# Opening order of a gated attention and feed-forward kernel: loads, products and parts, weight rebuilds, crossings

### What is the reference?

```
x = x + tanh(g_xattn) * xattn(layernorm(x), ctx, ctx)       # 16 heads of 32, Wq Wk Wv Wo 512x512, biases
h = concat([layernorm(x), -layernorm(x)])                   # 1024 wide
h = relu(s0 * (h @ pm1(k0))) * 2                            # k0: 1024 x 2048
h = relu(s1 * (h @ pm1(k1))) * 2                            # k1: 2048 x 2048
x = x + tanh(g_ffn) * (s2 * (h @ pm1(k2)))                  # k2: 2048 x 512
```

### Which lines change?

x and Wq are loaded first, then ctx and Wk; k1's first quarter is loaded without a wait. In FIRST the queries come ahead of the keys, and a product (Q, K, V) and the making of its parts (QP, KP, VP) are separate items, mostly a step apart. The constants from the scalars are made after the second unit's scores instead of ahead of the first; the first group's masked keys are made on VectorE, the others on GpSimd. Layer one's weights (W0) are rebuilt by column quarters instead of row quarters, one in FIRST and three in slots 0, 1 and 3 of chunk 0's feed-forward; the second half of k0 is kept in W1's unused space. T1 of chunk 1 is made after slot 0; its queries are in slots 4, 6, 8 and 10 instead of 1, 3, 5 and 7. SyncE loads k1's third quarter in slot 18 of chunk 0, no longer ahead of the key bounce and the crossings. LATE_WEIGHTS is laid out anew, from slot 6 to 41. The two layer norms have buffers of their own for mean and deviation. From chunk 1's feed-forward on the slots hold what they held.

```diff
-    for g, slot in enumerate((1, 3, 5, 7)):
-        weave(slot, "Q", g)
-        weave(slot, "QS", g)
-    for g, slot in enumerate((3, 5, 13, 17)):
-        weave(slot, "QL", g)
...
-    LOOP_ITEMS = [item for slot in sorted(WEAVE) for _, item in WEAVE[slot]]
-
-    def woven(s, last=False):
-
-        return [(ahead, item) for ahead, item in WEAVE.get(s, ()) if not (last and (ahead == 2 or item[0] == "LOAD"))]
-
-    FIRST = [(0, (kind, n)) for kind, n in (
-        ("CX", 0), ("CX", 1), ("LN", 0), ("LN", 1), ("N1", 0), ("N1", 1), ("K", 0), ("T1", 0), ("T1", 1), ("K", 1),
-        ("K", 2), ("K", 3), ("KM", 0), ("CUT_Q", 0), ("CUT_Q", 1), ("CUT_Q", 2), ("CUT_Q", 3), ("SCALARS", 0),
-        ("KM", 1), ("Q", 0), ("KM", 2), ("V", 0), ("S", 0), ("Q", 1), ("KM", 3))]
-    BETWEEN = {1: [("XB", 0), ("XB", 1)], 2: [("Q", 2)], 4: [("K", 4), ("Q", 3)], 5: [("K", 5), ("CUT_O", 0)],
-               6: [("K", 6), ("CUT_O", 1), ("W0", 0)], 7: [("K", 7), ("CUT_O", 2), ("W0", 1)],
-               8: [("CUT_O", 3), ("W0", 2)], 9: [("W0", 3)]}
+
+
+    QUERIES, QUERIES_0 = {}, {}
+    for woven_in, later in ((QUERIES, 0), (QUERIES_0, 3)):
+        for g in range(G):
+            woven_in.setdefault(1 + 2 * g + later, []).extend([(1, ("Q", g)), (1, ("QS", g))])
+        for g, slot in enumerate((3 + later, 5 + later, 13, 17)):
+            woven_in.setdefault(slot, []).append((1, ("QL", g)))
+    QUERIES_0[0] = [(1, (kind, t)) for kind in ("N1", "T1") for t in range(TT)]
+    LOOP_ITEMS = [item for where in (QUERIES, WEAVE) for slot in sorted(where) for _, item in where[slot]]
+
+    def woven(s, f):
+
+        items = (QUERIES if f else QUERIES_0).get(s, []) + WEAVE.get(s, [])
+        if f == CHUNKS - 2:
+            items = [(ahead, item) for ahead, item in items if ahead == 1 and item[0] != "LOAD"]
+        return items
+
+
+    def first(*items):
+        return [(0, (kind, n)) for kind, n in items]
+
+    FIRST = first(("LN", 0), ("LN", 1), ("N1", 0), ("N1", 1), ("T1", 0), ("T1", 1), ("CQ", 0), ("CQ", 1), ("CX", 0),
+                  ("CQ", 2), ("CQ", 3), ("CX", 1), ("Q", 0), ("Q", 1), ("QP", 0), ("K", 0), ("KP", 0), ("K", 1),
+                  ("QP", 1), ("KM", 0), ("KP", 1), ("KM", 1), ("S", 0))
+    BETWEEN = {0: first(("V", 0)), 1: first(("VP", 0), ("Q", 2), ("K", 2)),
+               2: first(("QP", 2), ("KP", 2), ("KM", 2), ("SCALARS", 0)), 3: first(("Q", 3), ("K", 3), ("XB", 0)),
+               4: first(("QP", 3), ("KP", 3), ("KM", 3), ("XB", 1), ("CO", 0)),
+               5: first(("K", 4), ("CL", 0), ("CO", 1)), 6: first(("KP", 4), ("K", 5), ("CL", 1), ("CO", 2)),
+               7: first(("KP", 5), ("K", 6), ("CL", 2), ("CO", 3)), 8: first(("KP", 6), ("K", 7), ("CL", 3)),
+               9: first(("KP", 7), ("W0", 0))}
     for k in range(U + 2):
-        FIRST += [(0, (kind, k + ahead)) for kind, ahead in (("S", 1), ("EX", 0), ("PV", -2)) if 0 <= k + ahead < U]
-        FIRST += [(0, item) for item in BETWEEN.get(k, ())]
-        FIRST += [(0, ("PT", k - 1))] if 0 <= k - 1 < U else []
-    FIRST += [(0, ("CT", 0)), (0, ("CT", 1))]
-    FIRST += [(1, (kind, t)) for kind in ("LN", "N1", "T1") for t in range(TT)]
-    FIRST += [(0, item) for item in (("WO", 0), ("WO", 1), ("N2", 0), ("N2", 1))]
-    LAST_V = [(0, ("V", 1))]
-    FIRST_PE = FIRST + LAST_V + [(0, ("T2", 0)), (0, ("T2", 1))]
-    FIRST += [(0, ("T2", 0)), (0, ("T2", 1))] + LAST_V
+        FIRST += first(*((kind, k + ahead) for kind, ahead in (("S", 1), ("EX", 0), ("PV", -2)) if 0 <= k + ahead < U))
+        FIRST += BETWEEN.get(k, [])
+        FIRST += first(("PT", k - 1)) if 0 <= k - 1 < U else []
+        FIRST += first(("CT", k - 8)) if k >= 8 else []
+    FIRST += [(1, ("LN", 0)), (1, ("LN", 1))]
+    FIRST += first(("WO", 0), ("WO", 1), ("N2", 0), ("N2", 1), ("V", 1), ("T2", 0), ("T2", 1))
     FIRST_ITEMS = [item for a, item in FIRST if a == 0]
 
-    LATE_WEIGHTS = ({0: (0, 0), 2: (0, 1), 4: (1, 0), 6: (0, 2), 8: (0, 3), 10: (2, 0), 11: (1, 1), 13: (1, 2),
-                     15: (1, 3), 17: (0, 4), 18: (3, 0), 19: (2, 1), 21: (2, 2), 23: (2, 3), 27: (1, 4),
-                     29: (3, 1), 31: (3, 2), 33: (3, 3), 36: (2, 4)}, {9: (3, 4)})
+    FIRST_FFN = {0: ("W0", 1), 1: ("W0", 2), 3: ("W0", 3), 5: ("VP", 1)}
+    LATE_WEIGHTS = ({6: (0, 0), 11: (1, 0), 13: (0, 1), 16: (0, 2), 18: (2, 0), 20: (0, 3), 22: (1, 1), 24: (0, 4),
+                     26: (1, 2), 28: (3, 0), 29: (1, 3), 31: (1, 4), 32: (2, 1), 34: (2, 2), 35: (2, 3), 36: (2, 4),
+                     37: (3, 1), 39: (3, 2), 41: (3, 3)}, {9: (3, 4)})
 
     ON_PE = ("Q", "S", "PV", "WO")
     LOOP_BANK = {item: 5 + n % 3 for n, item in enumerate(i for i in LOOP_ITEMS if i[0] in ON_PE)}
-    KIND_BANKS = {"CX": (6, 7), "K": (6, 7), "Q": (6, 7), "V": (4, 4), "S": (0, 1), "PT": (2, 3), "PV": (4, 5),
-                  "T1": (2, 3), "CT": (2, 3), "WO": (0, 1), "T2": (6, 7)}
+    KIND_BANKS = {"V": (4, 4), "S": (0, 1), "PT": (2, 3), "PV": (4, 5), "T1": (2, 3), "CT": (2, 3), "WO": (0, 1)}
     FIRST_BANK = {item: KIND_BANKS[item[0]][item[1] % 2] for item in FIRST_ITEMS if item[0] in KIND_BANKS}
...
+    FIRST_BANK.update((item, 6 + n % 2)
+                      for n, item in enumerate(i for i in FIRST_ITEMS if i[0] in ("CX", "Q", "K", "T2")))
...
-        k0_b = H0_f[:, KT * D:KT * D + KT * F // 4].bitcast(u8).rearrange("p (k n) -> p k n", k=KT)
...
+        k0_b = W1[:, :, 4].rearrange("p k i n -> p k (i n)").bitcast(u8)
...
+            load(Y_flat, x_v[0], x_loaded)
+            load(Wq_f, by_rows(Wq), wq_in)
             load(ctx_f, ctx.rearrange("(b p) d -> p b d", p=P), ctx_in)
-            load(Y_flat, x_v[0], x_loaded)
             load(Wk_f, by_rows(Wk), wk_in)
-            load(Wq_f, by_rows(Wq), wq_in)
             load(Wv_f, by_rows(Wv), wv_in)
             load(Wo_f, by_rows(Wo), wo_in)
             k0_rows = k0.rearrange("(a k p) n -> a p k n", a=2, p=P)
             load(k0_a.bitcast(u32), k0_rows[0], k0_in)
             load(k0_b.bitcast(u32), k0_rows[1], k0_in)
+            load_k1(sp, 0)
             sp.wait_ge(n1_ready, NT)
             sp.wait_ge(xb_ready, NT)
             load(Y_flat, x_v[1], x_loaded)
-            load_k1(sp, 0)
             load(W2[:, :, :].bitcast(u32), by_rows(k2), k2_in)
             load_k1(sp, 1)
-            sp.wait_ge(v_done, BATCHES)
-            load_k1(sp, 2)
             sp.wait_ge(wq_lo, KT)
             load_k1(sp, 3)
...
-                    for ahead, item in woven(s, f == CHUNKS - 2):
+                    for ahead, item in woven(s, f):
                         attend(item, f + ahead)
+                    if f == 0 and slot == ("L1", 1, P2):
+                        sp.wait_ge(v_done, BATCHES)
+                        load_k1(sp, 2)
                     if f and slot == ("L2P", GROUPS - 1, 1):
                         store(f - 1)
                     if f and slot == ("L1", 0, P6):
...
                 kind, n = item
-                if kind == "K":
+                if kind == "KP":
                     b, m = divmod(n, KT)
                     pool.wait_ge(k_hi, n + 1)
                     pool.tensor_tensor(KHL[:, 1, m, b * P:(b + 1) * P], Kf[n], KHL[:, 0, m, b * P:(b + 1) * P],
                                        ALU.subtract).then_inc(k_lo, 1)
-                if kind == "KM":
+                if kind == "KM" and n:
                     pool.wait_ge(head_made, 4)
+                    pool.wait_ge(k_lo, n + 1)
                     for hl in range(2):
-                        if hl == 0:
-                            pool.wait_ge(k_hi, n + 1)
-                        else:
-                            pool.wait_ge(k_lo, n + 1)
                         pool.tensor_tensor(
                             Kb[:, hl, n, :].rearrange("p (j k) -> p j k", j=4),
                             KHL[:, hl, n, 0:P].rearrange("p (o k) -> p o k", o=1).to_broadcast([P, 4, P]),
                             own_head[:, :].rearrange("p (j o) -> p j o", o=1).to_broadcast([P, 4, P]),
                             ALU.mult).then_inc(k_masked, 1)
+
             def add_bias(a, t):
                 pool.tensor_tensor(X[:, t, :], Y[:, t, :], bo_b[:, :], ALU.add).then_inc(xb_ready, 1)
...
+                if kind == "KM" and n == 0:
+                    dve.wait_ge(head_made, 4)
+                    for hl in range(2):
+                        dve.wait_ge(k_lo if hl else k_hi, 1)
+                        V_.tensor_tensor(
+                            Kb[:, hl, 0, :].rearrange("p (j k) -> p j k", j=4),
+                            KHL[:, hl, 0, 0:P].rearrange("p (o k) -> p o k", o=1).to_broadcast([P, 4, P]),
+                            own_head[:, :].rearrange("p (j o) -> p j o", o=1).to_broadcast([P, 4, P]),
+                            ALU.mult).then_inc(k_masked_0, 1)
...
-                    a, b = words(k0_a[:, n, :]), words(k0_b[:, n, :])
...
+                    for half in range(2):
+                        first_word = half * F // 8 + n * QW // 4
```

(73 more changed lines are left out.)

### What does the profiler show before the change?

One profiled execution on the slowest core, in us unless ns is written; L12 is line 12 of the kernel. 1 busy time (PEld: TensorE's weight loads), 2 busy tenths in 40 slices (PEclk: granted clock), 3 DMA queues, 4 the chain that ended last, 5 costly groups with the idle time before them and its releaser, 6 DMA issues.

```text
span 1601.1 us, 46093 instructions
## 1 busy us (share of the span) xinstructions
PE 1525.5 (95%) x19856; PEld 1297.7 (81%) x19856; DVE 942.0 (59%) x1924; ACT 674.0 (42%) x1568; POOL 168.8 (11%) x275
## 2 busy tenths in 40 slices
PE   5549999999999999999999999999999999999998
PEld 3428778888888888888888889888888988889887
DVE  6729865664656566565656656565655656565442
ACT  2414244352635435263544525354452535445231
POOL 4000101001010100102010010202001020201100
PEclk9779999999999999999999999999999999999999
DMA  7252315243332424343252433324243432424100
GB/s 239 50 119 66 68 52 90 58 98 66 85 70 60 89 59 97 64 88 74 58 98 47 99 61 94 68 63 98 45 98 61 94 67 67 94 49 99 28 28 14
DMA packets 278226, 120.95 MB, mean 76 GB/s; under 512 B 243464, under 2 KB 259848, under 8 KB 277896
## 3 DMA queue, kind: packets, MB, share of 16 engines
q1 hardware_dynamic: 275960, 117.48, 33.9%
q10 hardware_dynamic: 2064, 0.53, 0.1%
HBM read 37.76 MB, written 16.78 MB: 34 GB/s over the span
## 4 chain that ended last, share of the span: by engine, by line
PE 79%; DVE 9%; ACT 4%; DMA 3%; issue 2%; SPq 1%; POOL 0%; DVEq 0%; ACTq 0%; POOLq 0%
PE bank L1215 19%; PE bank L1216 19%; PE bank L1182 7%; PE bank L1183 7%; PE bank L1232 6%; PE bank L1233 6%; ACT Pf L513 2%; PE bank L1100 2%; PE bank L1101 2%; PE bank L1102 2%; PE bank L1084 2%; DVE nmax L787 2%; PE bank L1086 2%; PE bank L1085 2%; DMA PT<-Phl 1%
## 5 line engine op out<-in xcount | busy, mean ns | idle before, releaser
L1215 PE MATMUL bank<-H,W 128*128 128x128 f16 x6720 | 778.3, 219 | 5.1 <-ACT C L606 4.0
L1216 PE MATMUL bank<-H,W 128*128 128x128 f16 x6720 | 778.0, 219 | 0.0
L1215 PEld LDWEIGHTS bank<-H,W 128*128 128x128 fp8e5 x6720 | 655.4, 98 | 17.3 <-ACT C L606 9.7
L1216 PEld LDWEIGHTS bank<-H,W 128*128 128x128 fp8e5 x6720 | 657.4, 98 | 7.1
L1182 PE MATMUL bank<-hT,W 128*128 128x256 f16 x1024 | 227.2, 273 | 3.3 <-DVE hT L729 1.7
L1183 PE MATMUL bank<-hT,W 128*128 128x256 f16 x1024 | 227.1, 273 | 0.0
L513 ACT ACTIVATE Pf<-bank,nmax 128x128 f32<-128x128 f32 x512 | 146.3, 368 | 143.5 <-DVE nmax L787 134.6
L1232 PE MATMUL bank<-W,h 128*128 128x512 fp8e5 x512 | 194.0, 379 | 1.6 <-DVE h L835 1.6
L1233 PE MATMUL bank<-W,h 128*128 128x512 fp8e5 x512 | 194.0, 379 | 0.0
L462 POOL TENSOR_TENSOR attn<-pvs 128x128 f32<-128x128 f32 x120 | 75.4, 629 | 1024.9 <-DVE pvs L800 1024.9
L827 DVE TENSOR_TENSOR C<-bank,C 128x256 f32<-128x256 f32 x180 | 76.2, 423 | 162.4 <-ACT C L606 89.9
(11 more groups left out here) (128 smaller groups left out, 1890.8 us busy)
## 6 DMA issues: line engine op xcount, KB each, us to landing
Qst<-q_bounce SPq DMA_DIRECT2D x120, 128.0 KB, 2.7
Y<-in_x_dram SPq DMA_DIRECT2D x16, 512.0 KB, 3.8
R<-X SPq DMA_DIRECT2D x16, 512.0 KB, 3.5
q_bounce<-Qhl SPq DMA_DIRECT2D x120, 64.0 KB
out_dram<-R SPq DMA_DIRECT2D x15, 512.0 KB, 2.6
W<-in_L_ffn_k_dram SPq DMA_DIRECT2D x8, 512.0 KB, 8.0
PT<-Phl SPq DMA_TRANSPOSE x120, 3.1
H<-in_L_xattn_Wk_dram SPq DMA_DIRECT2D x1, 1024.0 KB, 9.7
```

What stands on the lines that cost most here:

```text
L1215: mm(o, w, H0[:, 0, i, b_of, :], start=first, stop=False, skip_group_check=True)
L1216: last = mm(o, w, H0[:, 1, i, b_of, :], start=False, stop=i == PAIRS - 1, skip_group_check=True)
```

### How fast was the old version?

| | |
|---|---|
| median of three runs | 1603.56 us |
| the profiled execution | 1602.88 us, span 1601.1 us, mean granted clock 0.986 |
| TensorE matmul busy | 1525.5 us (95%) |
| VectorE / ScalarE / GpSimd busy | 942.0 / 674.0 / 168.8 us |
| first matmul of chunk 0's feed-forward | at 89.85 us |
| a half of a k1 quarter (512 KB), issue to landing | median 8.0 us |
| key bounce, last of it handed on by SyncE | at 107.11 us |

### Did it help?

About level: a run takes 0.36% less time than it did.

The changed kernel takes 1597.33 us, the median of six runs (1594.22 to 1598.79), against 1602.88 us (1601.46 to 1603.7) for six runs of the kernel before: a ratio of 0.9964, 95% interval 0.9951 to 0.9977. It is faster by 5.6 us, where 23.5 were forecast, and outside the range of 1568 to 1590 us.

What follows compares the result with a forecast made beforehand. The prediction took the order of things before TensorE's steady run, not TensorE, to be the bound. Crossing 18.5 plus front 7 less feed-forward 2 gave 23.5 us off 1603.6: 1580 us, range 1568 to 1590.

Steps and rivals of the forecast that it cites:

- The crossing would no longer wait: At chunk 1's first queries: key bounce over before the feed-forward, 17 to 20 of the 21 us wait back.
- Chunk 0's feed-forward would lose about 2 us: In chunk 0's feed-forward: VectorE, already nearly full, takes rebuilds, bunched weight steps and a late quarter; about 2 us lost.
- The first scores some 8 us earlier: At the front: scalar work moves behind the first scores, x and Wq land earlier; first scores some 8 us earlier.
- Of these 7 kept: At the front: the eight units, paced largely by VectorE, which takes in the scalar work, keep 7 us of the gain.
- The strongest way to the other side: Crossing still waits behind the bounce, late quarter's some 10 us passes to TensorE, 7 gained in front: 1607 us; slower 0.03.

### Why was the prediction wrong: the stall went, and a late load and bunched weight steps gave most of it back?

The main cause: of the 20.3 us that the freed crossing (the DMA transpose of chunk 1's inputs) won, 14.4 were lost again in the feed-forward of chunk 0, first of all because k1's third quarter is loaded in the slot in which VectorE needs it. With that load alone issued after the first slot, the changed kernel took 1589.2 us instead of 1597.3, 8.1 less.

- **The crossing would no longer wait: right.** 17 to 20 us of a 21 us wait were expected back. The wait fell to 0.7 us, and the key bounce was handed on by 87.2 us, before the feed-forward began at 88.26, as had been forecast. That the stall came from SyncE's order is shown by the kernel before with only the load of k1's third quarter, and the wait in front of it, moved behind the crossing: 1581.1 us against 1603.6, 22.5 us off, more than the whole change brought. The prediction named the loads and the bounce as what SyncE sat behind. It did not name the wait: SyncE had stood 42.3 us, until 87.13, at that load for the last product of the values.
- **Chunk 0's feed-forward would lose about 2 us: wrong, and the step that failed.** It lost 14.4. This term had named the dangers, the late load and the weight steps bunched in the last slots, and then priced them at 2 us, because TensorE had lost only 4.6 us of 200 there before. That loss was measured with all four quarters in place and the steps spread from the first slot. The load's price could be read before: SyncE comes to it only behind a crossing that waits for VectorE, and VectorE's next weight step wants its data, so VectorE idles through the transfer. VectorE stood 8.34 us, TensorE 7.5 us behind it.
- **The weight steps were a second cause.** Even with the early load, chunk 1's first product still waited 5.4 us, as VectorE had weight steps of 2.28 us queued ahead of layer two's last low parts. With the load early and the steps in their old slots as well the kernel took 1584.3 us, 4.9 less again, and that wait was 1.6 us, as in the kernel before. Load and steps together cost 13 us. Chunk 0's feed-forward was then still 4.6 us longer than in the kernel before with the freed crossing alone (104.4 against 99.8 us); a 3.7 us wait for chunk 1's queries, on their way through DRAM, stands in the former and not in the latter, and is most of that. Why it arose, no run took apart.
- **The first scores some 8 us earlier: right. Of these 7 kept: wrong.** The scores came at 24.77 us instead of 32.77, but the feed-forward began at 88.26 instead of 89.85 us, 1.6 us kept. The prediction had VectorE as the pace of the eight units of scores. What cost the front its gain was the keys: with product and parts in successive steps, GpSimd's masks for the third and fourth group came 5.0 and 4.8 us after TensorE stood ready. With these keys a step earlier in the list, and nothing else changed, the feed-forward began at 82.24 us, 7.6 us before the old time, and the kernel took 1591.3 us.
- **The size and the range.** 23.5 us were forecast, 5.6 measured. The feed-forward's term was off by 12.4 us, the front's by 5.4, chunk 1's 1.9 us had no term, and the crossing's was better by 1.8; together these are the 17.9 us missing up to chunk 2. The strongest way to the other side that the prediction gave put the late quarter's wait at some 10 us, passed whole to TensorE, but coupled it with a crossing that stays late. The wait came true at 8.34 us, of which 7.5 reached TensorE, and the crossing was in time.

### What carries over to other kernels?

When a change takes a transfer out of an in-order queue, look at both ends: what it held up, and what step of its consumer stands ahead of it in the new place. What it held up includes its conditions: a wait in front of one load, here 42.3 us, holds every later transfer of that list. If the issue comes only behind the consumer's step just before the one that needs the data, the whole latency is exposed, here 8.3 us with the crossing ahead of it. The cure here was to issue it right behind the urgent transfers, 37 us earlier. A low loss under the old order is no allowance for a new one: price each moved wait from issue to landing, and each moved step by what is queued behind it on its engine.

### What had not been expected of the hardware

An idle stretch of TensorE cost more than its length. After the 5.38 us wait at the end of chunk 0 the granted clock stood at 0.50, the lower of the two levels (1.2 GHz), and the first 18 or so products ran at half rate, one every 0.21 us instead of every 0.11. Stretch and single matmuls of the changed kernel:

```profile
204.78:208.20 3.42, 3.42 (x17) 2.36 (x18) 0.00 (x0) 0.00 (x0) 0.00 (x0) 0.50 0.00 0
```

```profile
204.78 0.37 PE L1210 MATMUL bank<-hT,W 128*128 128x256 f16 x1 [5.38 <-DVE h L852]
204.95 0.42 PE L1211 MATMUL bank<-hT,W 128*128 128x256 f16 x1
...
208.63 0.27 PE L1211 MATMUL bank<-hT,W 128*128 128x256 f16 x1
```

From 204.78 to 210.04 us, where chunk 1's first queries begin, the 32 products took 5.26 us; before the change they took 3.49 us (212.22 to 215.71). That is 1.8 of the 1.9 us by which chunk 1 is longer. The Trainium skill's page "TensorE: Matmul & The Clock Gate", in the part on the HAM clock gate, says that "the default state is throttled, and activity releases the throttle"; the rows above agree.

The long stall of the kernel before had cost more than its length too. Behind it, before the change:

```profile
114.45:117.60 3.15, 3.15 (x15) 2.17 (x16) 0.00 (x0) 0.39 (x2) 0.00 (x0) 0.50 0.16 62
```

With the crossing freed alone the granted clock was 1.00 through chunk 0's feed-forward, and TensorE was busy 95.46 us there instead of 97.21. So that stretch became 22.6 us shorter (99.76 against 122.37) for a wait of 20.95 us.

Of the 7.5 us by which TensorE is busier in the changed kernel at an equal count of matmuls, 3.5 lie ahead of chunk 0's feed-forward, 1.9 in it, 1.8 in chunk 1 and 0.3 behind. For chunk 1 the rows above show the cause. In chunk 0's feed-forward the granted clock was 0.83 from 140 to 160 us, where the 7.5 us wait ends, against 1.00 in the same window before. What made the 3.5 us of the opening is not shown.
